# One order of TensorE's work for all later steps: values ahead of the fold, the turn of the maxima behind the queries

**Profile.** One profiled execution on the slowest core, in us unless ns is written; L12 is line 12 of the kernel. 1 busy time (PEld: TensorE's weight loads), 2 busy tenths in 40 slices (PEclk: granted clock), 3 DMA queues, 4 the chain that ended last, 5 costly groups with the idle time before them and its releaser, 6 DMA issues.

```text
span 168.2 us, 4824 instructions
## 1 busy us (share of the span) xinstructions
PE 160.8 (96%) x1750; PEld 141.6 (84%) x1750; DVE 129.7 (77%) x309; ACT 122.8 (73%) x243; POOL 130.1 (77%) x148
## 2 busy tenths in 40 slices
PE   7988998999999999999999799999999999999993
PEld 5567877897998899799889779989987899999992
DVE  3589896688788788888778767888998847766674
ACT  3658798887898788889888678988888594533520
POOL 0468986598988889888888959889998998877401
PEclk9999999999999999999999999999999999999999
DMA  5996143525563665456776655444546111122204
GB/s 153 283 260 201 36 96 79 161 56 126 145 165 85 168 163 118 130 140 158 95 180 155 113 131 141 97 95 102 106 94 145 31 31 35 33 66 64 62 0 156
DMA packets 28230, 19.57 MB, mean 116 GB/s; under 512 B 19504, under 2 KB 23088, under 8 KB 28208
## 3 DMA queue, kind: packets, MB, share of 16 engines
q1 hardware_dynamic: 28208, 19.28, 46.7%
HBM read 9.63 MB, written 1.05 MB: 64 GB/s over the span
## 4 chain that ended last, share of the span: by engine, by line
PE 79%; DVE 5%; DMA 4%; POOL 3%; issue 2%; SPq 2%; ACT 2%; POOLq 0%; DVEq 0%; ACTq 0%
PE ps_t L948 25%; PE ps_a L948 20%; PE ps_s L948 15%; PE ps_c L948 14%; DMA x_sb<-x_rows_dram 4%; PE ps_s L1042 2%; SPq L265 2%; DVE q_hl L747 2%; POOL p_lo L476 1%; DVE stats L713 1%; DVE mx L754 1%; ACT q_hl L518 1%; POOL wffn_lo L441 1%; POOL v_lo L430 1%; PE ps_s L1069 1%
## 5 line engine op out<-in xcount | busy, mean ns | idle before, releaser
L476 POOL TENSOR_TENSOR p_lo<-p_f,p_hi 128x1024 f16<-128x1024 f32 x32 | 68.6, 2144 | 13.0 <-ACT p_hi L576 13.0
L754 DVE TENSOR_REDUCE mx<-ps_s 128x2 f32<-128x512 f32 x64 | 44.1, 691 | 14.1 <-PE ps_s L948 13.2
L559 ACT ACTIVATE p_f<-ps_t 128x1024 f32<-128x1024 f32 x32 | 32.7, 1023 | 11.8 <-PE ps_t L948 11.7
L576 ACT ACTIVATE p_hi<-ps_t 128x1024 f16<-128x1024 f32 x32 | 32.7, 1023 | 0.0
L747 DVE TENSOR_TENSOR q_hl<-ps_a,q_hl 64x256 fp32r<-64x256 f32 x64 | 27.1, 423 | 2.1 <-ACT q_hl L518 0.7
L518 ACT ACTIVATE q_hl<-ps_a 64x256 fp32r<-64x256 f32 x64 | 24.1, 377 | 5.3 <-PE ps_a L948 4.0
L948 PEld LDWEIGHTS ps_c<-v_hi,p_hi 128*128 128x128 f16 x256 | 23.7, 99 | 5.0 <-issue 4.1
L948 PE MATMUL ps_c<-v_hi,p_hi 128*128 128x65 f16 x256 | 26.9, 196 | 0.5 <-POOL p_lo L476 0.5
L948 PE MATMUL ps_s<-k_hi,q_hl 128*128 128x256 f32 x128 | 26.4, 290 | 0.6 <-DVE q_hl L747 0.6
L948 PE MATMUL ps_c<-v_lo,p_hi 128*128 128x64 f16 x256 | 26.7, 193 | 0.0
L948 PE MATMUL ps_c<-v_hi,p_lo 128*128 128x65 f16 x256 | 26.7, 193 | 0.0
(11 more groups left out here) (166 smaller groups left out, 371.8 us busy)
## 6 DMA issues: line engine op xcount, KB each, us to landing
q_hm<-q_hl SPq DMA_DIRECT2D x32, 128.0 KB, 2.3
wo<-w_o_dram SPq DMA_DIRECT2D x8, 320.0 KB, 3.5
f1w<-w_f_dram SPq DMA_DIRECT2D x8, 288.0 KB, 3.5
wq<-w_q_dram SPq DMA_DIRECT2D x8, 256.0 KB, 3.3
out_dram<-x_sb SPq DMA_DIRECT2D x8, 128.0 KB, 1.8
ct<-ch SPq DMA_TRANSPOSE x33, 3.0
x_sb<-x_rows_dram SPq DMA_DIRECT2D x2, 256.0 KB, 4.0
wkr<-w_kr_dram SPq DMA_DIRECT2D x8, 64.0 KB, 2.4
```

What stands on the lines that cost most here:

```text
L476: nc.gpsimd.tensor_tensor(p_lo[:, b].rearrange("p j h s -> p (j h s)"), p_f32[:, b % 2, :], p_hi[:, b].rearrange("p j h s -> p (j h s)"), ...
L559: nc.scalar.activation(p_f32[:, b % 2, :], scores_t, ACT.Exp)
L576: nc.scalar.activation(p_hi[:, b].rearrange("p j h s -> p (j h s)"), scores_t, ACT.Exp).then_inc(phi_set, 1)
L754: nc.vector.tensor_reduce(mx[:, b, 2 * h:2 * h + 2], ps_s[:, h, :].rearrange("p (c l) -> p c l", c=SC), AX_X, ALU.max).then_inc(max_set, 1)
```

**Starting point.**

| what | before |
|---|---|
| median of three runs | 169.3 us |
| the profiled execution, its own time | 169.96 us |
| its span | 168.2 us |
| TensorE busy, matmuls | 160.8 us, 96% |
| weight loads | 141.6 us, 84% |
| VectorE, ScalarE, GpSimd busy | 77%, 73%, 77% |
| TensorE's share of the chain that ended last | 79% |
| granted clock of TensorE, mean | 1.00 |
| p_lo of GpSimd (L476), one | 2144 ns; 13.0 us idle in all before it, for ScalarE's p_hi |
| p_f of ScalarE (L559), one | 1023 ns; 11.7 us idle in all before it, for TensorE's ps_t |

**Task.**

```python
B, S, L = (2, 128, 128)
DIM_Q, H, K, D_C, D_CQ, R = (256, 16, 128, 64, 192, 64)
...
q_hk = (hidden_q @ Wq.T).reshape(b, s, H, K)
q_big = jnp.einsum('bshk,hkq->bshq', q_hk, w_kc_q)
...
kv_rope = kv_c * cos[None] + _rotate_half(kv_c) * sin[None]
q_r = jnp.einsum('bshq,hqr->bhsr', q_big, W_qr)
k_r = jnp.einsum('bld,hdr->bhlr', kv_rope, W_kr)
scores = jnp.einsum('bhsr,bhlr->bhsl', q_r, k_r)
attn = jax.nn.softmax(scores, axis=-1)
ctx_c = jnp.einsum('bhsl,bld->bhsd', attn, kv_rope)
ctx_lat = jnp.einsum('bhsd,hkd->bshk', ctx_c, w_kc_kv)
out = ctx_lat.reshape(b, s, H * K) @ Wo.T
...
x = x + jnp.tanh(g_xattn[0]) * _L0_xattn_ref(_layernorm(x, axis=-1), ctx_512, ...)
x = x + jnp.tanh(g_ffn[0]) * _L0_ffn_ref(_layernorm(x, axis=-1), ...)
```

**Patch.** In the loop over pairs 1 to 7 the values' matmuls are issued directly behind the second half of the scores, and the fold behind them; before, the fold came first. The turn of the maxima is always issued behind the queries; before it stood ahead of them, but for b = 3 of pairs 1 to 5 and steps 26, 27, 28 and 30, where it already stood behind. The last output fold (step 30) was behind the values already and stays there. The other engines' programs are the same.

```diff
--- before.py
+++ after.py
@@ -252,7 +252,6 @@
 
             return isinstance(p, int) and p == 0 and b == 0
 
-        SHORT = (STEPS - 6, STEPS - 5, STEPS - 4, STEPS - 2)
         KV_0 = 2 * SC * DC
         KV_1 = KV_0 + SC * DC
         LN_GROUPS = (range(0, 2), range(2, 4), range(4, 6), range(6, NT))
@@ -1195,31 +1194,28 @@
                     p1, b1 = p + (b + 1) // B, (b + 1) % B
                     p2, b2 = p + (b + 2) // B, (b + 2) % B
                     g = 4 * p + b
-                    short = (p <= NP - 3 and b == 3) or g in SHORT
-                    if looks_1 and not short:
-                        turn_maxima(p1, b1)
                     if is_at_most(p, NP - 2) or b + 3 < B:
                         queries_next(p + (b + 3) // B, (b + 3) % B)
-                    if looks_1 and short:
+                    if looks_1:
                         turn_maxima(p1, b1)
                     if looks_2:
                         scores(p2, b2, 1)
                     scores_t(p, b)
                     if looks_2:
                         scores(p2, b2, 0)
+                    if b >= 2:
+                        values(p, b - 2)
+                    else:
+                        values(p - 1, b + 2)
                     if b == 0:
                         wait(pe, phi_set, g)
                         fold_n(p - 1)
                     elif is_at_most(p, NP - 3):
                         wait(pe, phi_set, g)
                         (None, fold_1, fold_2, fold_3)[b](p + 2)
-                    if b >= 2:
-                        values(p, b - 2)
-                        if p == NP - 1 and b == 2:
-                            wait(pe, phi_set, g)
-                            fold_n(p)
-                    else:
-                        values(p - 1, b + 2)
+                    elif p == NP - 1 and b == 2:
+                        wait(pe, phi_set, g)
+                        fold_n(p)
                     if p == NP - 1 and b == B - 2:
                         project(0, 0, 4)
                     if p == NP - 1 and b == B - 1:
```

**Estimate beforehand.** TensorE was taken to bound the loop, with no work removed. 169.3 + 0.8 (turn) + 0.6 (fold) - 0.4 (queries' load) + 0.6 (step 28) = 170.9 us, 8 times in 10 between 169.5 and 172.2.

**After the run.** The kernel now needs 1.7% more time.

The changed kernel takes 172.12 us (median of 4 runs, 171.72 to 173.35). The ratio to the kernel before is 1.0172, 95% interval [1.0119, 1.0224], which on 169.44 us is 2.9 us more. The profiled execution took 171.72 us, with a span of 169.9 us.

The account below looks back on a forecast made before the run.

Parts of the forecast that it names:

- The turn: Turn of the maxima behind the queries: 0.89 us instead of 0.84 to the next scores, some 17 steps, about +0.8 us.
- GpSimd's idle time absorbs this: Middle of the loop: the fold's copy and p_hi come about 0.6 us later, but GpSimd's idle time covers it; no cost.
- Step 28: Step 28: the later fold copy delays p_lo, which the values of step 30 wait for; +0.6 us.
- the folds with 64 columns: Fold entered from the values: its first load comes late, half of 0.1 us in each of 12 steps; about +0.6 us.
- a hidden load of the queries: Queries behind the fold: their first load hides behind the fold's longer matmuls; credited 0.4 us.
- The late ScalarE: ScalarE, late by 0.6 us in each step, makes the queries wait; strongest way to end far slower, no size given.
- The faster end: Fold entry and turn cost nothing, 0.09 us of queries' load hidden in 17 steps: about 168.2 us; faster by over 0.2%: 0.13.

**Why the prediction was wrong.**

The prediction was slower, 170.9 us with a range of 169.5 to 172.2 us. The direction was right. The measured 1.72% is 2.9 us where the sum had 1.6 us, so the loss came out nearly twice as large; on the 169.3 us that the sum started from it makes 172.2 us, the upper end of the range. The main cause is where the fold stands. With the fold moved behind the values alone, the kernel lost 1.63% (2.8 us); with the turn of the maxima moved behind the queries alone, 0.24% (0.4 us). And of the fold's loss, the largest piece, some 1.5 us, is a wait for a bank of PSUM: TensorE may not write the next transposed scores before two engines have read the fold's result there. With the bank set free one copy earlier and TensorE's order unchanged, the length of a pair fell from 14.93 to 14.74 us and that of step 28 from 3.69 to 3.23 us; with the third fold and the fold of step 28 put back ahead of the values, to 14.67 and 3.03 us (before: 14.39 and 3.04 us).

- **The turn.** Forecast: +0.8 us, 0.05 us in 17 steps. Measured with the turn alone moved: a pair takes 14.58 us against 14.39, so about 0.8 us in five pairs. Behind the turn, which holds TensorE for 0.03 us, the two matmuls of the scores hold it for 0.32 us, behind the queries for 0.23. The entry of the loop gave 0.23 us back, which the forecast left out, since there TensorE no longer waits for maxima ahead of the queries. Net 0.6 us by the lengths of the steps, 0.4 us by the ratio, whose interval (-0.5 to +1.3 us) also holds zero.

- **The step that failed: the later copy was priced at nothing in the middle of the loop, because "GpSimd's idle time absorbs this".** The forecast saw that the fold's copy comes about 0.6 us later and followed it through the exponential p_hi to GpSimd. That far it was right: in step 20 the copy begins 2.78 us behind the step's first transposed scores in place of 2.13, and no matmul waits for p_lo in the middle of the loop, before or after. It overlooked the other one who waits for that copy. The transposed scores of the next step write the bank that the fold used, and must wait until ScalarE and then VectorE have read it. Before, the values, the turn, the queries and one half of the scores lay between; after, the values are no longer among them. In one pair of the changed kernel the last matmul of the third fold (the third stage of the queries' fold) ended at 95.16 us, and what lay between would have let TensorE go on at 96.11, 0.95 us later; the two copies and their semaphores held the bank until 96.19, 1.03 us. From pair to pair the transposed scores behind the third fold took 1.09 to 1.10 us and not 0.93. When the bank was set free by ScalarE's copy alone, with TensorE's order unchanged, they took 0.93 us again, and a pair took 0.19 us less. Over five pairs (74.49 us against 5 x 14.74) this is about 0.8 us, forecast as nothing.

- **Step 28.** Forecast: +0.6 us, by p_lo of that step, for which the values of step 30 wait. Measured: +0.66 us in steps 28 to 30, but by the bank again: TensorE sat idle for 0.57 us ahead of the transposed scores of step 29 until VectorE's n_lo was done. The size was right by luck: the forecast had the waiter wrong, and the wait it named did not grow, as the weight loads stood idle for 0.27 us ahead of the values of step 30 in both kernels. With this fold alone put back ahead of the values, the three steps took 9.48 us, as before the change (9.47).

- **TensorE's own order.** Forecast: +0.6 us for the folds with 64 columns (the output folds and the first stage), read off a single late load in step 30, and 0.4 us back for a hidden load of the queries. Neither was there as put. Behind the last of the values the output fold begins 0.12 us later in the loop (83.26 to 83.38), where step 30 has 0.23. And the queries' load is not hidden: the first of their matmuls holds TensorE for 0.22 us behind the output fold and 0.20 behind the third, as behind the values, where the others hold it for 0.12. In sum an output fold behind the values costs nearly nothing: with its values, queries and turn it takes 2.33 us against 2.31 with the turn alone moved. The dear one is the third, which the forecast had not priced: 0.92 us behind the values against 0.84 behind the scores. It has eight short matmuls with a load of its own for each. Its first load begins 0.11 us ahead of its matmul behind the scores (77.53, 77.64) and 0.03 us ahead behind the values (79.16, 79.19), whose matmuls start every 0.03 us. The Trainium skill, "TensorE: Matmul & The Clock Gate", section "Step-by-step: what each phase is for", says that TensorE pulls the next weight load ahead while a matmul is running. The trace agrees: behind the long matmuls of the queries the load of the scores begins 0.12 us ahead of its matmul (79.91, 80.03), and behind the short turn 0.03 us (79.72, 79.75). In five pairs this order cost about 0.4 us for the third fold (putting it back gave 1.2 us, of which 0.8 was the bank) and 0.4 us for the others (73.3 us with the third fold back, 72.9 with the turn alone moved), against a net forecast of 0.2.

- **The sum.** 0.6 (turn) + 0.8 (bank, five pairs) + 0.66 (step 28) + 0.8 (order) + 0.24 (steps 24 to 27) makes 3.1 us, which is what the steps' lengths show in sum (101.50 to 104.57 us). Of the 0.24 us, 0.08 is the bank once more (step 24 takes 3.83 us, and 3.75 with the bank set free earlier), 0.10 is step 25, and the rest is order. Each term is good to about 0.1 us.

- **The late ScalarE**, named as the way to end far slower by making the queries wait, did show once, at step 25: TensorE began the queries at 116.92 us, right behind VectorE's last low part of the queries (116.00 + 0.86), which itself had waited for ScalarE's part (115.22 + 0.75). That step took 3.15 to 3.16 us in the kernels that had the turn and the output fold of step 24 both moved, save for one execution with a pause there, and 3.05 to 3.07 with neither or one of them moved. That the queries' late start makes this 0.10 us is read from the timeline; no run sets it right. In the rest of the loop the changed kernel's wait table names no wait of TensorE's matmuls for the queries' parts.

- **The faster end.** The forecast had 168.2 us if entering the fold cost nothing, the turn were free and 0.09 us of load were hidden in each of 17 steps. These terms, with its own +0.6 us for step 28, make 168.4 us. The turn was not free and the load was not hidden; entering the output fold from the values did cost next to nothing.

**What to carry to other kernels.**

When a producer is moved later in an in-order queue, list everyone who waits for what is made of it, and first of all who needs its buffer back. Two engines that empty a bank in turn set a least distance between the matmul that fills it and the one that reuses it; here it was 1.03 us, and it is read off the timeline as the end of the fold, the two copies and the next matmul. Work of the same queue that stands between the two is what covers that distance, so a reordering that takes it out costs time even when no work is added and the engine stays 96% busy.

**What the runs showed of the hardware.**

- A bank that two engines empty in turn is held for 1.03 to 1.04 us after the fold (95.16 to 96.19, 126.83 to 127.87), of which the copies are 0.39 and 0.42 us. From the end of the second copy to the first matmul into the bank were 0.15 us (127.72 to 127.87, 96.04 to 96.19). The Trainium skill, "PSUM — Partial Sum Buffer", section "PSUM bank collisions raise a hardware error", says that two engines may not be at one bank, in the same quarter of its partitions, at the same time and that semaphores have to keep them apart. No run here lets two engines into a bank at once, so only the price of keeping them apart is shown.

- The order of the same instructions changed their cost on TensorE without any wait: 2.39 us for the third fold, values, turn and queries, 2.46 us with the last two swapped, 2.55 us with the first two swapped as well. A 256-column f32 matmul with a load of its own holds TensorE for 0.12 us behind its like and for 0.20 to 0.21 us behind matmuls that hold it for 0.03 us (the values, the turn).

- The row of maxima, 2.0 KB a transfer, can make TensorE pause. In the changed kernel with the fold of step 28 ahead, the chain gives one such transfer 3.96 us; from issue to landing, transfers into the same tile take 2.2 us at the fastest, 2.3 us in the median and 3.6 us at the slowest. Chain of waits of that kernel:

```profile
93.00 3.96 DMA q_hm<-mxt
...
97.06 0.94 PE ps_t L947 x3
```

Its wait table has 0.8 us of idle TensorE for it, once, and step 19 took 4.86 us in place of 4.02. Single pauses of 0.1 to 1.1 us stood at different steps in different executions, and they are as large as what single parts of this change cost. What makes a transfer late was not tried.
